# Transposing the row maxima on VectorE and placing them through DRAM, in a fused pre-norm attention and linear layer

**Trace summary.** One profiled execution on the slowest core, in us unless ns is written; L12 is line 12 of the kernel. 1 busy time (PEld: TensorE's weight loads), 2 busy tenths in 40 slices (PEclk: granted clock), 3 DMA queues, 4 the chain that ended last, 5 costly groups with the idle time before them and its releaser, 6 DMA issues.

```text
span 2034.6 us, 78182 instructions
## 1 busy us (share of the span) xinstructions
PE 2002.7 (98%) x31626; PEld 1139.0 (56%) x31626; DVE 1858.9 (91%) x5375; ACT 1524.0 (75%) x2540; POOL 1367.9 (67%) x1153
## 2 busy tenths in 40 slices
PE   6999999999999999999999999999999999999998
PEld 3455555555555555555555555555555555555554
DVE  8999999999999999999999999999999999999984
ACT  2577877777877777777787777787777787777674
POOL 5557666777766777766777676777766777766632
PEclk9999999999999999999999999999999999999999
DMA  5334344344344344344344344344434344334321
GB/s 157 119 110 131 107 116 133 103 127 130 106 119 130 99 130 131 106 117 129 104 127 130 106 115 135 99 130 126 112 112 136 100 129 131 107 112 127 99 81 38
DMA packets 177746, 236.60 MB, mean 116 GB/s; under 512 B 30377, under 2 KB 115721, under 8 KB 177385
## 3 DMA queue, kind: packets, MB, share of 16 engines
q1 hardware_dynamic: 163850, 225.30, 39.4%
q10 hardware_dynamic: 13534, 6.30, 1.2%
HBM read 53.54 MB, written 18.84 MB: 36 GB/s over the span
## 4 chain that ended last, share of the span: by engine, by line
PE 93%; DVE 1%; ACT 1%; issue 1%; POOL 0%; DMA 0%; ACTq 0%; DVEq 0%; POOLq 0%
PE ps_s L516 31%; PE ps_o L541 22%; PE ps_misc L489 18%; PE ps_misc L476 13%; PE ps_misc L463 4%; PE ps_t L528 3%; PE ps_misc L551 2%; DVE junk L792 1%; ACT pt L1068 0%; DVE ps_t L802 0%; DMA den<-den_dram 0%; PE ps_t L729 0%; DVE x L818 0%; ACT x_res L985 0%; POOL x_in L1284 0%
## 5 line engine op out<-in xcount | busy, mean ns | idle before, releaser
L792 DVE CUSTOM_DVE_ANT_1 junk<-ps_s,alibi 128x512 bf16<-128x512 f32 x1972 | 1285.0, 689 | 132.0 <-PE ps_s L516 109.0
L1068 ACT ACTIVATE pt<-ps_t 128x1024 f32<-128x1024 f32 x1024 | 1048.4, 1024 | 386.5 <-DVE ps_t L802 379.6
L528 PE MATMUL ps_t<-at 64*128 64x512 f32 x2048 | 763.9, 452 | 4.6 <-ACT pt L1068 4.3
L516 PE MATMUL ps_s<-at 64*128 64x512 f32 x2004 | 760.0, 457 | 4.1 <-DVE row_max L792 3.4
L541 PE MATMUL ps_o<-pt,v_one 128*17 128x128 f32 x16384 | 637.8, 273 | 0.8 <-ACT pt L1068 0.6
L541 PEld LDWEIGHTS ps_o<-pt,v_one 128*17 128x17 f32 x16384 | 441.7, 98 | 196.1 <-issue 46.7
L802 DVE SCALAR_TENSOR_TENSOR ps_t<-behind,slope,ps_t 128x256 f32<-128x256 f32 x1024 | 493.6, 482 | 18.5 <-PE ps_t L528 18.5
L516 PEld LDWEIGHTS ps_s<-at 64*128 64x128 f32 x2004 | 334.4, 184 | 249.4 <-issue 111.4
L528 PEld LDWEIGHTS ps_t<-at 64*128 64x128 f32 x2048 | 338.9, 184 | 16.0 <-ACT pt L1068 12.0
L476 PE MATMUL ps_misc<-xt,wqkv_t 128*32 128x256 f32 x4096 | 306.5, 390 | 3.7 <-ACT raw L1050 2.5
L1260 POOL TENSOR_TENSOR halves<-rope_a,swapped 128x512 fp32r<-128x512 f32 x126 | 159.1, 1284 | 179.5 <-DMA swapped<-rope_b 179.5
(11 more groups left out here) (123 smaller groups left out, 1758.7 us busy)
## 6 DMA issues: line engine op xcount, KB each, us to landing
at<-halves SPq DMA_DIRECT2D x189, 512.0 KB, 4.0
swapped<-rope_b SPq DMA_DIRECT2D x254, 128.0 KB, 2.6
x_in<-in_L_attn_x_dram SPq DMA_DIRECT2D x32, 512.0 KB, 5.7
num<-o_sb SPq DMA_DIRECT2D x510, 32.0 KB, 2.2
spread<-recip_dram SPq DMA_DIRECT2D x126, 128.0 KB
x_res<-in_L_attn_x_dram SPq DMA_DIRECT2D x31, 512.0 KB, 4.3
out_dram<-y SPq DMA_DIRECT2D x31, 512.0 KB, 3.2
at<-turned SPq DMA_DIRECT2D x60, 64.0 KB
```

Source lines behind the costliest of these rows:

```text
L516: pe.matmul(scores_bank(n, t), operand(n, 0)[:, t * P:(t + 1) * P], operand(n, 1), start=True, stop=True).then_inc(s_done, 1)
L528: pe.matmul(ps_t[:, j, :], operand(n, 1)[:, j * P:(j + 1) * P], operand(n, 0), start=True, stop=True).then_inc(t_done, 1)
L792: dve.tensor_tensor_reduce(unused, scores_bank(n, t), table, 1.0, LOWEST, ALU.add, ALU.max, row_max[:, hb % 2, t, hh:hh + 1]).then_inc(max ...
L1068: act.activation(pt[:, h % 2, 2 * pair:2 * pair + 2, :], ps_t[:, 2 * pair:2 * pair + 2, :], ACT.Exp).then_inc(exp_done, 1)
```

**Timings so far.**

- median of 3 runs: 2039.37 us (2038.91 to 2041.55)
- profiled execution: 2035.88 us, its span 2034.6 us
- granted TensorE clock: 0.997 of full speed
- TensorE busy: 2002.7 us (98%)
- VectorE busy: 1858.9 us (91%)
- ScalarE busy: 1524.0 us (75%)
- GpSimd busy: 1367.9 us (67%)
- chain of waits that ended last: TensorE 93%, VectorE 1%, ScalarE 1%

**Task.**

```python
q = q * cos + _rotate_half(q) * sin
k = k * cos + _rotate_half(k) * sin
attn = jnp.einsum('bhqd,bhkd->bhqk', q, k) * SCALE
diff = jnp.where(diff > 0, 0.0, diff)                     # diff = key position - query position
attn = attn + (diff[None, :, :] * slopes[:, None, None] * MAX_BIAS)[None]
w = jax.nn.softmax(attn, axis=-1)
out = jnp.einsum('bhqk,bhkd->bhqd', w, v)                 # then @ proj_w.T + proj_b
...
x = x + _L0_attn_ref(_layernorm(x), ...)
x = x + _L0_ffn_ref(_layernorm(x), ...)                   # x @ W.T + b + (x @ V_r) @ C.T
```

**Patch.**

`max_rows` is gone. GpSimd writes the two parts in the order row, part, pair, tile, so that the 32 columns of each row half are one 32-wide block. VectorE turns the 128x64 array in blocks of 32x32 with one instruction (`turn_maxima`) at the end of half 1 of slot 8 (halves 17 and 1 of a batch's 32). SyncE's queue writes each row half to DRAM (`park_max`), which joins the four partition blocks into rows of 512, and reads it back into `at` (`place_max`); before, ScalarE's queue did nearly all placements straight from `turned`. ScalarE's copy of the turned rows is gone. The first `QK` chunk is spread as 1, 1, 1, 1 pieces and the second begins one half later; the second `V` bank begins one half earlier as 1, 1, 2. Of the halves with two pieces, halves 10 and 2 of 32 get one, and halves 17 and 1 get one piece in place of the turning products. The rotations of the first two chunks come one slot later.

```diff
-QK = ((-22, (2, 1, 1)), (-19, (1, 1, 1, 1)), (-8, (2, 2)), (-3, (1, 1, 1, 1)))
-V = ((-6, (1, 1, 2)), (2, (2, 2)))
+QK = ((-22, (1, 1, 1, 1)), (-18, (1, 1, 1, 1)), (-8, (2, 2)), (-3, (1, 1, 1, 1)))
+V = ((-6, (1, 1, 2)), (1, (1, 1, 2)))
...
-ROTATE = (-10, -8, -3, 0)
+ROTATE = (-9, -7, -3, 0)
...
+        max_dram = nc.dram_tensor("max_dram", (2 * NB, 2, 8, N), F32).ap()
...
             dst = at[row:row + STEP + 1:STEP, b % 2, f, :, 0, :]
+            queue.wait_ge(max_parked[r], 16 * (hb + 1))
+            queue.dma_start(dst.bitcast(F32), max_dram[hb, r]).then_inc(max_placed[r], 16)
+
+        def park_max(queue, hb, r):
+
             queue.wait_ge(max_turned, hb + 1)
-            queue.dma_start(dst.bitcast(F32), max_t[8 * r:8 * r + 8, :].bitcast(F32)).then_inc(max_placed[r], 16)
+            dst = max_dram[hb, r].rearrange("m (t k q) -> k (m t) q", t=T, k=BLOCKS)
+            queue.dma_start(dst, max_t[:, r * BLOCK:(r + 1) * BLOCK]).then_inc(max_parked[r], 16)
...
-            def max_rows(hb):
-                bank = misc_bank("max")
-                pe.wait_ge(max_split, hb + 1)
-                for t in range(T):
-                    ins = pe.transpose(bank[0:2 * 8, t * P:(t + 1) * P], max2[:, t, :], ident[:, :])
-                misc_filled(ins, ("max", hb), max_turned, hb + 1)
...
-                    if hb is not None and half == 1:
-                        max_rows(hb)
...
+            def turn_maxima(hb):
+                dve.wait_ge(max_split, hb + 1)
+                if hb:
+                    for r in range(2):
+                        dve.wait_ge(max_parked[r], 16 * hb)
+                dve.transpose(max_t[:, :], max2[:, :]).then_inc(max_turned, 1)
...
                     if nt is not None:
                         diagonal_bias(nt, half)
+                    hb = half_at(slot, 8)
+                    if hb is not None and half == 1:
+                        turn_maxima(hb)
...
-                hb = half_at(slot, 8)
-                if hb is not None and half == 1:
-                    act.wait_ge(misc_full, full_at["max", hb])
-                    if hb:
-                        for r in range(2):
-                            act.wait_ge(max_placed[r], 16 * hb)
-                    act.copy(max_t[:, :], ps_misc[0:2 * 8, :]).then_inc(max_turned, 1)
...
-                hb = half_at(slot, 9)
-                if hb:
-                    place_max(act, hb, 1)
...
-                hb = half_at(slot, 8)
-                if hb is not None:
-                    place_max(act, hb, 0)
...
-                dst = max2[:, :, :].rearrange("p t (r e i) -> p t r e i", r=2, e=2)
+                dst = max2[:, :].rearrange("p (r e i t) -> p t r e i", r=2, e=2, i=PAIRS)
...
-                if half_at(slot, 9) == 0:
-                    place_max(sp, 0, 1)
+                hb = half_at(slot, 9)
+                if hb is not None:
+                    for r in range(2):
+                        park_max(sp, hb, r)
+                    for r in range(2):
+                        place_max(sp, hb, r)
                 hb = eighth_at(slot, SWAP)
```

More of the change, by code:

```diff
@@ L76 @@
 CHUNK = 64
+BLOCK = 32
+BLOCKS = P // BLOCK
 def shape_constants():
@@ L178, in layer @@
         row_max = sb("row_max", [P, 2, T, 8])
-        max2 = sb("max2", [P, T, 2 * 8])
+        max2 = sb("max2", [P, 2 * 8 * T])
+        max_t = sb("max_t", [P, 2 * 8 * T])
         turned = sb("turned", [P, N], F32R)
-        max_t = turned[0:2 * 8, :]
         no_max = turned[HALF:HALF + M_ROWS, :].bitcast(F32)
@@ L244, in layer @@
         max_placed = [sem("max_placed_r0"), sem("max_placed_r1")]
+        max_parked = [sem("max_parked_r0"), sem("max_parked_r1")]
         t_done = sem("t_done")
@@ L1199, in split_max @@
                 src = row_max[:, hb % 2, :, :].rearrange("p t (i r) -> p t r i", r=2)
-                dst = max2[:, :, :].rearrange("p t (r e i) -> p t r e i", r=2, e=2)
+                dst = max2[:, :].rearrange("p (r e i t) -> p t r e i", r=2, e=2, i=PAIRS)
                 pool.tensor_tensor(dst[:, :, :, 0, :].bitcast(F32R), src, one, ALU.mult).then_inc(max_high, 1)
                 pool.wait_ge(max_high, hb + 1)
-                pool.tensor_tensor(dst[:, :, :, 1, :], src, dst[:, :, :, 0, :], ALU.subtract).then_inc(max_split, 1)
+                pool.tensor_tensor(dst[:, :, :, 1, :].bitcast(F32R), src, dst[:, :, :, 0, :], ALU.subtract).then_inc(max_split, 1)
             pool.memset(minus_half[:, :], -0.5)
```

**Forecast.** TensorE was taken to set the pace (busy 98%), VectorE close behind (91%); 29 us from shorter halves, less some 8 for transpositions and 3 for residual additions, net about 18, gave 2021 us, range 2008 to 2036.

**Outcome.** New time over old: 1.0392, so slower.

| | before | after |
|---|---|---|
| median | 2040.46 us (2038.91 to 2043.48, 4 runs) | 2118.99 us (2111.89 to 2133.72, 4 runs) |
| ratio | | 1.0392, 95% interval 1.0333 to 1.0452 |
| span of the profiled execution | 2034.6 us | 2110.6 us |
| granted TensorE clock | 0.997 | 0.983 |

The change made the kernel 3.9% slower; 2021 us had been forecast. The turning products are gone and TensorE has 256 instructions fewer, yet it is busy longer than before. The page after the change: busy time, share of the span, instructions; then two groups (busy, mean of one in ns, idle time before them and what ended it); the last is a line of VectorE's own table.

A forecast was written before the change was run, and what follows sets the result against it.

The forecast's parts named there:

- this should just fit: SyncE's queue: first placed row there near 1011.7, before its product, at 1012.49 before and about 0.4 us sooner after the change.
- two transfers in series: SyncE's queue, behind four numerators: the placement of the maxima rows becomes two transfers, at the numerators' 2.2 us.
- whose issue ends at 1007.28: SyncE's queue: end of issue of the four numerators ahead of the placement, the starting point for the row near 1011.7.
- The margin of 0.4 us: Placed rows: first row near 1011.7, against a product that starts about 0.4 us sooner than 1012.49.
- The way to a slower kernel: SyncE's queue: transfers 2 us longer, TensorE waits over 1 us every batch, swaps later, 2050 us; chance of slower 0.08.
- the gain of the freed halves: TensorE: two halves from 1.79 to 1.72 us, two from 2.10 to 1.72; 0.90 us a batch, 29 us before deductions.
- The transposition: VectorE: 64 of 128x64, estimated 0.2 us each, nearly all exposed after half 1, partly after 17; gives back some 8 us.

**Why the prediction was wrong.**

**The main cause.** The rows of maxima reach the operand too late, because on SyncE's queue they are issued behind four numerators that themselves wait for GpSimd. TensorE then stands in half 6 of most batches, 38.4 us in all, and in 11 of 31 batches it afterwards runs at a granted clock of 0.50. With only the order of issue turned, rows first and numerators after, the kernel took 2039.92 us, ratio 1.0001 to before (0.9992 to 1.0011), where the change as made took 2118.99: 79 us. With TensorE's wait for the rows taken out and every transfer kept it took 2067.34 us. In halves 6 to 8 (of the 32 of a batch) the change cost 2.18 us a batch, and with the order turned 0.01.

**The step that failed: "this should just fit".** That is, two transfers in series, issued behind the four numerators, would land before TensorE needs the rows. The forecast had the first row in place near 1011.7 and the product that needs it 0.4 us sooner than 1012.49. Three things were wrong with it.

- *The sampled batch was an early one.* Numerators "whose issue ends at 1007.28" was read from one batch. There the issue ends 3.8 us after the first product with the values in half 1; over 28 batches of the kernel before it ends after 3.64 to 6.01, median 4.99. The margin of 0.4 us was smaller than the spread of the quantity it rested on. Even with these old times the rows would have come late in the median batch: the placements follow the numerators by 2.1 us and land about 2.2 us after their issue (1041.33 to 1043.55), 9.3 us after that product, and TensorE wants them at 8.65 (its halves of 1.72, 2.18, 2.10 and 2.10, and 0.55). This is an estimate from those medians.
- *The timing of the queue was held fixed, though the change moves it.* Parks and placements stand ahead of the swaps on an in-order queue, and the rotations come a slot later. GpSimd's sums start 9.6 us after the first product with the values in half 17 instead of 6.4, the last stacks are issued by 23.0 instead of 19.6, the spread of the reciprocals at 26.7 instead of 24.7, and the numerators at 3.4 us after the first product with the values in half 1 instead of 2.0. Either part of the change is enough for that. Rotations a slot later in the kernel before, without the detour, push the numerators to 3.35 us, though there the kernel lost only 0.2% (ratio 1.0023). With the old rotations and the detour they are at 4.07 with the detour on SyncE's queue, where it delays the swaps, and at 2.47 with it on ScalarE's.
- *The way to a slower kernel was priced too low.* The forecast named a way to a slower kernel (waits of over 1 us for the rows in every batch, swaps later still, 2050 us), with a chance of 0.08. Its mechanism is the one that happened; 2119 us was far outside the range of 2008 to 2036. Missing was the clock: after a wait of 3.1 us two halves took 3.18 us each instead of about 1.9, so that wait of 3 us cost over 5. Over all batches the idle time was 38.4 us, 1.2 us a batch, about what that way had; but halves 6 to 8 lost 70 us. The Trainium skill, TensorE: Matmul & The Clock Gate, section "HAM oscillation — how this bites in real kernels", describes such idle gaps that put the array back to half its clock; the trace agrees, with 0.50 granted from 1043.5 to 1050 after the gap.

**A step that held: two transfers in series.** 2.2 us had been taken for each. The placements are issued 2.0 us after the parks and TensorE goes on 2.2 us after that: 4.2 us against 4.4. The Trainium skill, DMA: Bandwidth & Descriptors, section "Rules for kernel authors", has a DMA that reads what an earlier one wrote wait for the first one's semaphore before it is issued; the 2.0 us between the two issues are that wait in this trace.

**A step that held in sum: the gain of the freed halves.** 18 us net had been forecast; halves 1 to 3, 10 to 16 and 17 to 19 together lost 0.49 us a batch, 16 us. The transposition took 0.24 us, 0.2 had been estimated. The parts came out otherwise. With nothing in the place of the turning products (38.7 us busy), and the placements on ScalarE's queue, halves 1, 2, 17 and 18 won 1.6 us in all: an empty half lasted 1.4 us and the next one 2.5, as its score products wait for VectorE, which has the transposition besides. The moved pieces gave the gain, and only at half 2: halves 1 to 3 lost 0.35 us a batch. Half 10 became 0.44 us shorter, but halves 11 and 13 together 0.45 longer. From here on ScalarE runs for 4.6 us without a gap, exponentials and the sums for the second norm, in the run with the order turned:

```profile
1021.20 1.02 ACT L1072 ACTIVATE pt<-ps_t 128x1024 f32<-128x1024 f32 x1 [0.70 <-DVE ps_t L803]
1022.12 0.41 ACT L996 ACTIVATE x_res<-x 128x256 f32<-128x256 f32 x1
...
1022.52 0.41 ACT L996 ACTIVATE x_res<-x 128x256 f32<-128x256 f32 x1
...
1022.92 1.01 ACT L1072 ACTIVATE pt<-ps_t 128x1024 f32<-128x1024 f32 x1
1023.82 0.50 ACT L1001 ACTIVATE x_res<-x,minus_mean 128x256 f32<-128x256 f32 x1
...
1024.81 1.01 ACT L1072 ACTIVATE pt<-ps_t 128x1024 f32<-128x1024 f32 x1
```

An exponential and two such sums follow each other at 1.7 to 1.9 us, about the 1.95 us of half 11. Two pieces had hidden that. It was read from the trace and not isolated by a run.

**Why even the repaired order wins nothing.** The 0.49 us a batch are given back in half 0 (+0.28) and half 28 (+0.19). Half 0 waits for stacks late behind the held-up swaps: where it is late, its first score product starts 0.1 us after the last stack has landed, and with parks and placements on ScalarE's queue it was at 0.00. In half 28 ScalarE waits for the last denominators to land in DRAM (14.3 us in 8 batches with the order turned, never in the kernel before), and TensorE for ScalarE. It has the later rotations as one cause: they alone, in the kernel before, cost 0.13 us there; with old rotations and free swaps it was at 0.00, with old rotations and held-up swaps at +0.22, so either delay is enough; why those delays hold up the denominators' transfer is open. On ScalarE's queue the placement after half 17 came late instead (+0.39 us in halves 22 to 25), and the kernel took 2038.92 us, ratio 0.9991 (0.9978 to 1.0003), the same as before. Whether an order exists that keeps all of the gain was not tried.

**What to carry to other kernels.**

A transfer that is put on an in-order queue has two prices: what stands ahead of it decides when it lands, and what stands behind it is delayed by its issue and its waits. Follow both around one full period before calling a margin enough, and take the margin from all periods of the trace, not from one. Work taken from the engine that looks busiest is worth what the next limit of those very halves allows, here 1.6 us where 38.7 us of work were taken away and 15.2 us put on VectorE; and removing one wait can lay bare the next, as the run without TensorE's wait in half 6 showed: half 16 then cost 0.69 us a batch more than before.

**What the runs showed of the hardware.**

- A wait of TensorE of 3.1 us was followed by 6.5 us at a granted clock of 0.50 (1.2 GHz of 2.4), in which it was busy throughout; by 1050 it was back at 0.99. The clock fell after the wait in 11 of 31 batches; where half 6 had lasted only 2.9 to 3.6 us instead of 1.8, half 7 was at its usual 1.8 to 1.9.
- Issuing is not free on a busy queue. A park takes 0.6 us of SyncE's time, a placement 0.65, four numerators 2.5 to 7.2. The Trainium skill, DMA: Bandwidth & Descriptors, section "Issuing engines are not separate DMA queues", calls the saving from issuing on several engines usually small beside the DMA itself. Here the place in the queue decided 79 us, though the transfers themselves stayed the same.
- VectorE's transposition of 128x64 fp32 in 32x32 blocks took 0.24 us, and the next instruction started 0.16 us after it had begun.
